# Top-1 expert rows moved by indirect DMA instead of one-hot matrix products, with loads, fills, maxima and statistics moved in a macaron block

**Profile.** One profiled execution on the slowest core, in us unless ns is written; L12 is line 12 of the kernel. 1 busy time (PEld: TensorE's weight loads), 2 busy tenths in 40 slices (PEclk: granted clock), 3 DMA queues, 4 the chain that ended last, 5 costly groups with the idle time before them and its releaser, 6 DMA issues. The chain is left out here.

```text
span 2029.4 us, 34154 instructions
## 1 busy us (share of the span) xinstructions
PE 1844.6 (91%) x14452; PEld 780.7 (38%) x14452; DVE 1179.7 (58%) x1672; ACT 1185.5 (58%) x1379; POOL 44.7 (2%) x43
## 2 busy tenths in 40 slices
PE   2987999989888398979999999999999999999968
PEld 1862222222222186643333333333333333333336
DVE  5572222222212557747677777767676777768766
ACT  1318999999999321355555555555555555555532
POOL 2002000000000200010000000000000000000000
PEclk7999999999999699989999999999999999999979
DMA  5000000000000000100000000000000000000000
GB/s 139 1 1 2 1 1 1 1 1 1 1 1 1 1 1 16 28 1 1 1 2 1 1 1 1 2 1 2 1 1 2 1 2 1 1 1 1 1 2 21
DMA packets 21070, 12.58 MB, mean 6 GB/s; under 512 B 10928, under 2 KB 18736, under 8 KB 20912
## 3 DMA queue, kind: packets, MB, share of 16 engines
q1 hardware_dynamic: 20912, 10.32, 2.1%
HBM read 9.27 MB, written 1.05 MB: 5 GB/s over the span
## 5 line engine op out<-in xcount | busy, mean ns | idle before, releaser
L1350 ACT ACTIVATE s_a_probs<-banks 128x1024 f32<-128x1024 f32 x512 | 524.3, 1024 | 426.3 <-PE banks L1448 426.3
L1448 PE MATMUL banks<-s_a_q_rows,s_a_k_rows 64*64 64x512 f32 x4096 | 534.7, 592 | 2.1 <-PEq L1172 1.8
L1475 PE MATMUL banks<-s_a_probs,s_a_values 64*64 64x512 f32 x4096 | 532.8, 591 | 0.7 <-DVE s_a_weighted L1391 0.7
L1418 DVE TENSOR_TENSOR s_a_part_sum<-s_a_probs,s_a_part_sum 128x1024 f32<-128x1024 f32 x384 | 453.2, 1222 | 78.6 <-ACT s_a_probs L1350 78.6
L948 ACT ACTIVATE s_a_probs<-banks 128x1024 f32<-128x1024 f32 x512 | 475.3, 1072 | 19.6 <-PE banks L1033 19.6
L1054 PE MATMUL banks<-s_a_probs,s_a_v_strip 128*32 128x512 f32 x2048 | 274.0, 607 | 0.3 <-ACT s_a_probs L948 0.3
L1475 PEld LDWEIGHTS banks<-s_a_probs,s_a_values 64*64 64x64 f32 x4096 | 153.6, 133 | 288.5 <-issue 265.3
L1448 PEld LDWEIGHTS banks<-s_a_q_rows,s_a_k_rows 64*64 64x64 f32 x4096 | 150.3, 133 | 260.4 <-issue 248.6
L1033 PE MATMUL banks<-s_a_q_rows,s_a_k_rows 32*128 32x512 f32 x1024 | 131.0, 498 | 59.5 <-ACT s_a_probs L948 48.4
L1395 DVE RECIPROCAL s_a_inverse<-banks 128x512 f32<-128x512 f32 x32 | 107.4, 3358 | 90.3 <-PE banks L1488 90.3
L1033 PEld LDWEIGHTS banks<-s_a_q_rows,s_a_k_rows 32*128 32x128 f32 x1024 | 49.4, 182 | 274.4 <-ACT s_a_probs L948 267.4
(11 more groups left out here) (356 smaller groups left out, 1616.4 us busy)
## 6 DMA issues: line engine op xcount, KB each, us to landing
t_w_all<-in_L_ffn_w_dram SPq DMA_DIRECT2D x1, 2048.0 KB, 9.0
x_tokens<-in_L_attn_x_dram SPq DMA_DIRECT2D x4, 256.0 KB, 4.0
t_w_all<-in_L_ffn_w_dram SPq DMA_DIRECT2D x2, 512.0 KB, 5.9
out_dram<-x_tokens SPq DMA_DIRECT2D x4, 256.0 KB, 2.3
t_b_all<-in_L_ffn_b_dram SPq DMA_DIRECT2D x1, 512.0 KB, 8.1
a_w_all<-in_L_attn_Wq_dram SPq DMA_DIRECT2D x1, 512.0 KB, 4.4
a_w_all<-in_L_attn_Wk_dram SPq DMA_DIRECT2D x1, 512.0 KB, 6.7
a_w_all<-in_L_attn_Wv_dram SPq DMA_DIRECT2D x1, 512.0 KB, 8.3
```

The lines of the kernel that those rows point to most:

```text
L1350: nc.scalar.activation(probs[:, n % PROBS, :, :], ps[:, bank:bank + 2, :], ACT.Exp, scale=SCALE)\
L1418: nc.vector.tensor_tensor(part_sum[:, j % 2, :, :], probs[:, (it * NT + j) % PROBS, :, :], other, ALU.add)\
L1448: ins = nc.tensor.matmul(ps[half(c), bank, :], k_rows[half(s), par, kt * P + D * c:kt * P + D * (c + 1)], q_rows[half(s), it % 2, :], star ...
L1475: last = nc.tensor.matmul(ps[half(s), ACC + r, :], values[half(r), pair % 2, j, half(s)], probs[half(r), n % PROBS, s, :], start=(j == 0), ...
```

**Starting point.**

| | before |
|---|---|
| time, median of 3 runs | 2029.5 us |
| profiled execution: its own time, span | 2031.11 us, 2029.4 us |
| TensorE busy | 1844.6 us (91%) |
| VectorE busy | 1179.7 us (58%) |
| ScalarE busy | 1185.5 us (58%) |
| GpSimd busy | 44.7 us (2%) |
| mean granted TensorE clock | 0.97 of full speed |
| one-hot products of stage a's dispatch, TensorE busy | 19.2 + 18.3 us |
| one-hot products of stage a's return, TensorE busy | 25.5 + 25.0 us |
| 16 statistics at the start of stage a, VectorE | 3.19 us |

**Task.**

```python
x = x + 0.5 * top1_moe(layernorm(x))          # stage a
x = x + attention_16_heads_of_8(layernorm(x)) # "small" attention, stage a0
x = x + 0.5 * top1_moe(layernorm(x))          # stage b, same weights as a
x = x + 0.5 * top2_moe(layernorm(x))          # stage c
x = x + attention_16_heads_of_64(layernorm(x))# "wide" attention, stage a1
x = x + 0.5 * top2_moe(layernorm(x))          # stage d, same weights as c

def top1_moe(x):                              # 8 experts, 128 -> 512 -> 128
    gates = softmax(x @ wg)                   # [2048, 8]
    idx = argmax(gates)
    mask = one_hot(idx)
    place = cumsum(mask, axis=0) - 1          # place of a token within its expert
    mask = mask * (place < 256)               # capacity: later tokens are dropped
    dispatched[e, c] = the token with expert e and place c, or zeros
    h = gelu(dispatched @ w1 + b1)
    expert_out = h @ w2 + b2
    out[token] = gate * expert_out[its expert, its place], zero for a dropped token
```

**Patch.** Stage a and stage b no longer build one-hot matrices. A buffer of 2048 rows in device memory is cleared by one DMA; GpSimd then issues 16 indirect DMAs, one for each tile, which scatter the 128 normalised rows to their slots (dropped tokens carry an index out of bounds and are skipped). SyncE loads the buffer back in four chunks, TensorE transposes the tiles, and the experts run as before. Each expert's rows are stored to a second buffer, and 16 indirect DMAs gather the rows of the tokens, from which VectorE updates them.

The weight loads other than the two expert matrices are issued in the second block of stage a, no longer in the first, and the wide attention's loads in the second block of stage c. The zeros and ones of the small attention's value strips are written in stage a. The maxima of the bounds are taken by a TensorE product with the identity and a VectorE reduction. The statistics that stages b and d begin with are taken within the attentions, after the last updates.

```diff
-def moe_top1(k, tag, loads=None, x_loaded=None):
+def moe_top1(k, tag, loads=None, x_loaded=None, has_stats=False, idle=None):
+    slot_rows = nc.dram_tensor(f"t1_slot_rows_{tag}", (S, M), F32, kind="Internal").ap()
+    expert_rows = nc.dram_tensor(f"t1_expert_rows_{tag}", (S, M), F32, kind="Internal").ap()
+    NOWHERE = 2 * S - 1
...
         def fill():
+            nc.gpsimd.memset(token_rows[:], 0.0).then_inc(rows_zero, 1)
             nc.gpsimd.memset(mask[:, :, 0], 0.0)
-            nc.gpsimd.iota(slot_iota[:], [[1, S]], base=0, channel_multiplier=0, ...)
+        def clear_slots(k, sp):
+            sp.wait_ge(rows_zero, 1)
+            sp.dma_start(slot_rows.rearrange("(t p) m -> p t m", p=P), token_rows[:]).then_inc(slots_zero, 16)
+            if tag == "a":
+                load_expert_weights(k, sp)
...
+        @block.sync
+        def _(sp):
+            if loads:
+                loads(k, sp)
+            sp.wait_ge(scattered, NT * 16)
+            for c in range(NCH):
+                sp.dma_start(xd[:, c * TPC:(c + 1) * TPC, :], slots_of(slot_rows, c)).then_inc(xd_loaded[c], 16)
+            for e in range(E):
+                sp.wait_ge(eo_ready, e + 1)
+                sp.dma_start(expert_rows.rearrange("(t p) m -> p t m", p=P)[:, 2 * e:2 * e + 2, :],
+                             eo[:, 2 * e:2 * e + 2, :]).then_inc(stored, 16)
         @block.gpsimd
         def _(pool):
+            pool.wait_ge(slots_zero, 16)
             pool.wait_ge(slot_ready, 1)
+            for t in range(NT):
+                nc.gpsimd.indirect_dma_start(slot_rows[:, :], bass.IndirectOffsetOnAxis(slot_index[:, t:t + 1], 0),
+                                             xn[:, t, :], None, bounds_check=S - 1, oob_is_err=False)\
+                    .then_inc(scattered, 16)
+            if idle:
+                idle()
+            pool.wait_ge(rows_zero, 1)
+            pool.wait_ge(stored, E * 16)
+            for t in range(NT):
+                nc.gpsimd.indirect_dma_start(token_rows[:, t, :], None, expert_rows[:, :],
+                                             bass.IndirectOffsetOnAxis(slot_index[:, t:t + 1], 0),
+                                             bounds_check=S - 1, oob_is_err=False).then_inc(returned[t // TPC], 16)
...
+            for c in range(NCH):
+                dve.wait_ge(returned[c], TPC * 16)
+                for t in range(c * TPC, (c + 1) * TPC):
                     last = nc.vector.scalar_tensor_tensor(
-                        out=k.x[:, t, :], in0=ps[:, 4 + c, i * P:(i + 1) * P], scalar=half_gate[:, t:t + 1],
+                        out=k.x[:, t, :], in0=token_rows[:, t, :], scalar=half_gate[:, t:t + 1],
                         in1=k.x[:, t, :], op0=ALU.mult, op1=ALU.add)
...
+            turn(0)
+            turn(1)
+            pe.wait_ge(k.t1_loaded, 64)
             up(0)
-            for e in range(E):
+            up(1)
+            turn(2)
+            turn(3)
+            down(0)
+            for e in range(1, E):
...
-                pool.wait_ge(most_ready, 1)
-                nc.gpsimd.partition_all_reduce(norm[:, 5:6], norm[:, 4:5], P, RMAX).then_inc(reduced, 1)
...
+                pe.wait_ge(most_ready, 1)
+                nc.tensor.matmul(ps[0:1, 1, P:2 * P], norm[:, 4:5], k.ident[:], start=True, stop=True)\
+                    .then_inc(turned_norms, 1)
...
+                if it >= NI - NCH:
+                    dve.wait_ge(x_added, it + 1)
+                    for t in range(qc * TPC, (qc + 1) * TPC):
+                        nc.vector.bn_stats(k.stats[:, t, :], k.x[:, t, :])
```

More of the change, by code:

```diff
@@ L94, in __init__, with fill_value_strips @@
         self.a1_loaded = nc.alloc_semaphore("a1_weights_loaded")
+    def fill_value_strips(self):
+        pool = self.nc.gpsimd
+        pool.memset(self.v_strip[:], 0.0).then_inc(self.strip_zero, 1)
+        pool.wait_ge(self.strip_zero, 1)
+        pool.memset(self.v_strip[:, :, :, 8], 1.0).then_inc(self.strip_zero, 1)
     def place_attention_weights(self, ctx):
@@ L312, in moe_top1 @@
         mask = sb("t1_mask", [P, E, NT + 1], BF16)
-        slot_iota = sb("t1_slot_iota", [P, S])
+        token_rows = sb("t1_token_rows", [P, NT, M])
+        rows_zero, slots_zero = sem("t1_rows_zero"), sem("t1_slots_zero")
         def fill():
+            nc.gpsimd.memset(token_rows[:], 0.0).then_inc(rows_zero, 1)
             nc.gpsimd.memset(mask[:, :, 0], 0.0)
-            nc.gpsimd.iota(slot_iota[:], [[1, S]], base=0, channel_multiplier=0, allow_small_or_imprecise_dtypes=True)
-        layernorm(k, xn, tag, k.t1_wg, (k.gate_loaded, 16), loads, x_loaded=x_loaded, fill=fill)
+        def clear_slots(k, sp):
[3 more added lines that the diff above has]
+                load_expert_weights(k, sp)
+        layernorm(k, xn, tag, k.t1_wg, (k.gate_loaded, 16), clear_slots, has_stats=has_stats, x_loaded=x_loaded, fill=fill)
         w1, w2, b1, b2 = k.t1_w1, k.t1_w2, k.t1_b1, k.t1_b2
-        xn_hi = sb("t1_xn_hi", [P, NT, M], F32R)
-        xn_lo = sb("t1_xn_lo", [P, NT, M], F32R)
         shifted = sb("t1_shifted", [P, NT, E])
@@ L330, in moe_top1 @@
         own_base = sb("t1_own_base", [P, E, NT])
[L331 to L337, removed]
+        xd = sb("t1_dispatched_rows", [P, NT, M])
         xdT = sb("t1_dispatched", [M, S])
@@ L341, in moe_top1 @@
         eo = sb("t1_expert_rows", [P, NT, M])
[L342 to L345, removed]
+        (row_max, row_sum, best_ex, r_sum, gate, best_rank, cnt_own, base_own, keep, slot, half_gate) = [
+            stat[:, i, :] for i in range(11)]
         dve_step = sem("t1_dve_step")
@@ L354, in moe_top1 @@
+        scattered, stored = sem("t1_scattered"), sem("t1_stored")
+        xd_loaded = [sem(f"t1_xd_loaded{c}") for c in range(NCH)]
+        returned = [sem(f"t1_returned{c}") for c in range(NCH)]
+        turned, xd_ready = sem("t1_turned"), sem("t1_xd_ready")
         up_done, hidden_ready, down_done = sem("t1_up_done"), sem("t1_hidden_ready"), sem("t1_down_done")
-        eo_ready, back, back_ready, tokens_back = (sem("t1_eo_ready"), sem("t1_back"), sem("t1_back_ready"),
-                                                   sem("t1_tokens_back"))
+        eo_ready = sem("t1_eo_ready")
@@ L357, in moe_top1, with slots_of @@
         block = ctx.enter_context(nc.Block())
+        def slots_of(rows, c):
+            return rows.rearrange("(t p) m -> p t m", p=P)[:, c * TPC:(c + 1) * TPC, :]
+        @block.sync
[9 more added lines that the diff above has]
+                             eo[:, 2 * e:2 * e + 2, :]).then_inc(stored, 16)
@@ L359, in _ @@
         @block.gpsimd
         def _(pool):
[L361 to L365, removed]
-            pool.wait_ge(slot_ready, 1)
-            nc.gpsimd.tensor_tensor(slot_diag[:], k.ident[:].unsqueeze(1).to_broadcast([P, NT, P]),
-                                    broadcast_last(slot_kept, P), ALU.mult).then_inc(diag_ready, 1)
+            pool.wait_ge(slots_zero, 16)
@@ L374, in _ @@
             for c in range(NCH):
[L375 to L381, removed]
+                act.wait_ge(turned, c + 1)
                 nc.scalar.activation(xdT[:, c * CH:(c + 1) * CH], ps[:, 4 + c, :], ACT.Copy).then_inc(xd_ready, 1)
@@ L434, in _ @@
             link(nc.vector.tensor_tensor(slot, cnt_own, base_own, ALU.add))
[L436 to L444, removed]
@@ L446, in expert_out @@
-            def expert_out(e):
+            link(nc.vector.scalar_tensor_tensor(out=slot, in0=slot, scalar=-float(NOWHERE), in1=keep, op0=ALU.add,
+                                                op1=ALU.mult))
+            nc.vector.tensor_scalar(slot_index[:], slot, float(NOWHERE), None, ALU.add).then_inc(slot_ready, 1)
+            link(nc.vector.tensor_reduce(row_sum, ex[:], X_AXIS, ALU.add))
+            link(nc.vector.reciprocal(r_sum, row_sum))
+            link(nc.vector.tensor_tensor(gate, best_ex, r_sum, ALU.mult))
@@ L448, in expert_out @@
+            link(nc.vector.tensor_scalar(half_gate, gate, 0.5, None, ALU.mult))
+            for e in range(E):
                 dve.wait_ge(down_done, e + 1)
                 rows = ps[:, 4 + e % 4, 0:2 * M].rearrange("p (t m) -> p t m", m=M)
[L450 to L471, removed]
+                nc.vector.tensor_tensor(eo[:, 2 * e:2 * e + 2, :], rows, b2[:, e:e + 1, :].to_broadcast([P, 2, M]),
+                                        ALU.add).then_inc(eo_ready, 1)
+            for c in range(NCH):
+                dve.wait_ge(returned[c], TPC * 16)
+                for t in range(c * TPC, (c + 1) * TPC):
                     last = nc.vector.scalar_tensor_tensor(
-                        out=k.x[:, t, :], in0=ps[:, 4 + c, i * P:(i + 1) * P], scalar=half_gate[:, t:t + 1],
+                        out=k.x[:, t, :], in0=token_rows[:, t, :], scalar=half_gate[:, t:t + 1],
@@ L498, in _, with turn @@
                 .then_inc(counts_ready, 1)
[L500 to L505, removed]
```

(81 more changed lines are left out.)

41 lines of the change are left out of this document (15 added, 26 removed).

**Predicted.** One chain through six stages was taken to set the end, mostly improvable in the two Top-1 stages. 2029.5 less 27 (Top-1 stages) and 17 (smaller terms) gave 1985.5 us, shaded to 1990, range 1968 to 2024.

**Outcome.**

| | before | after |
|---|---|---|
| median (lowest to highest), us | 2029.39 (2029.22 to 2031.55) | 1980.05 (1976.31 to 1981.29) |
| span of the profiled execution, us | 2029.4 | 1979.6 |

A forecast was written before the change was run, and what follows sets the result against it.

The forecast's parts named there:

- The forecast's sum, 1985.5 us: Whole kernel: 2029.5 us less 27 for both Top-1 stages and 17 for the smaller terms, before shading.
- The transfers: Both Top-1 stages: 16 indirect transfers per pass, issued serially by GpSimd at 1.2 us each, 19 us per pass.
- 27 us for the dispatch and 26 us for the return: Top-1 passes after the change: issue plus 8 us at dispatch, 7 us at return; 7 and 9 us saved.
- the old dispatch at 34 us: First Top-1 stage before the change: from slot numbers (40.7 us) to the dispatch's last selection matrix (74.8 us).
- The clock after a pause: Start of the experts: TensorE, idle before, begins at granted clock 0.50 rather than 0.98, losing 2.5 us.
- The loads issued later: First Top-1's expert stage no longer waits for the issue of weight loads, 7.8 us before its first reduction.
- The maximum of the bound: Attention preparations: the small one's 5.6 us wait for GpSimd's maximum goes, saving 3 us; the wide one saves 1.5 us.
- Statistics inside the attentions: Both attentions: taking the statistics inside them saves perhaps 2.5 us twice.
- The shading to 1990 us: Whole kernel: the sum of 1985.5 us raised to 1990 because transfers in series might add uncounted receipts.

**Why the prediction was right.**

The main cause of the outcome is the one forecast. Indirect transfers in place of the one-hot products, with the shorter numbering that came with them, brought 31.2 us: with the one-hot products put back and all other parts of the change kept, and GpSimd's fill of the value strips held until the rows were gathered, the kernel took 2011.23 us instead of 1980.05. The other parts together brought 19.6 us (2030.84 to 2011.23). The forecast's sum, 1985.5 us, lies only 5.5 us above the measured time, and that closeness is partly luck: gains that weren't in it outweighed terms that fell short.

- **The transfers: right in mechanism, and right in net only because two errors cancelled.** The forecast was a pass set by GpSimd's issue of 16 transfers at an estimated 1.2 us, 27 us for the dispatch and 26 us for the return, and 13.5 us net per Top-1 stage. No row of the kernel before priced the 1.2 us; the issues stood 1.28 and 1.30 us apart, and the passes took 27.3 and 27.2 us in stage a. That issue sets the pass was shown for the return by gathering only half of each row: 27.33 us, 27.25 with whole rows. The Trainium skill ("DMA: Bandwidth & Descriptors", the anatomy of the SWDGE path) has a fit by which a 64 KB transfer would take an estimated 2.15 us, and calls descriptor generation small. The landing of 2.3 to 2.5 us agrees roughly, but here it is GpSimd's part, 16 in a row, that the engines wait for. Net, stage a gained 13.0 us between the slot numbers and the updated tokens, and stage b 12.8.
- **What cancelled in the dispatch.** The forecast took the last selection matrix to end at 74.8 us and put the old dispatch at 34 us. There is one more, written until 76.71 us, and the first expert product began at 79.19 us, so the old dispatch was 38.5 us and the change took 11.2 us off it, not 7. Against that the forecast set 2.5 us for a slow clock at the start of the experts, and the experts lost 5.8 us in stage a and 6.8 us in stage b. About 3 us of that is a wait that wasn't in the sum: TensorE stands 3.62 us for ScalarE's first hidden rows, 0.56 us before, because ScalarE copies the last dispatched rows first, and TensorE transposes those only after the first products of two experts. This is read from the trace and the program; another order wasn't tried.
- **115 us less TensorE work, 49 us less time.** In the two passes TensorE's products gave way to a wait. TensorE stands 26.9 us for the scattered rows in stage a, and VectorE 18.9 us for the gathered ones. The forecast priced this as a replacement of one wait by another, and that held.
- **The clock after a pause: the sign right, the place partly wrong.** TensorE did idle at a granted clock of 0.50, and the first sixteen products of the experts took 4.80 us for 3.69. After the 3.62 us wait the clock was down again (0.52 from 61 to 63 us), and the next sixteen took 3.56 us for 2.05; together 2.6 us in stage a, as forecast. Another loss wasn't foreseen: the small attention's preparation ran its first 13 us at 0.50 and took 26.07 us. In two kernels with the same pause, one with an all-reduce in the wide attention and one with extra GpSimd arithmetic, it had 0.70 and 0.69 and took 23.59 and 23.58 us; in a third, with half of each row gathered, it had 0.50 and took 25.98 us. So the pause alone doesn't explain it, and what decides when the clock rises stays open. Dummy products on TensorE in the pauses gave 1977.82 us, 2.2 less but inside the spread of 1976.31 to 1981.29; they ended 3.7 us before the rows came, and the experts still began at 0.50, so they don't settle it either.
- **The loads issued later: 7.8 us forecast, 6.8 measured** as the idle time before the expert block's first reduction (7.78 to 1.01 us); 0.9 us of it came back as waiting elsewhere.
- **The maximum of the bound.** For the small attention 3 us were forecast. The wait of 5.6 us for GpSimd's maximum is gone, and where the clock was 0.69 to 0.70 the preparation shrank from 26.72 (at 0.66) to 23.6 us, 3.1 us less. In the profiled execution of the changed kernel, at 0.50, 2.5 us of that were lost again. The maximum isn't shown to be the only cause: the change also moved a GpSimd fill of 6.92 us out of this preparation, and in the kernel before the all-reduce began 5.82 us after that fill had ended. Neither move was tried alone. For the wide attention 1.5 us were forecast and nothing came: VectorE waited 1.60 us for GpSimd's maximum before, and 1.62 us for TensorE's product after, and in both kernels ScalarE's copies of the values ended that block about 2 us later than the bound.
- **Statistics inside the attentions: 2.5 us twice, as forecast.** The separate step of about 2.5 us is gone after each attention; in the small one 0.8 us of it was lost inside the attention.
- **Two gains weren't in the sum.** The start: with no all-reduce left in the program, the statistics begin at 4.33 us instead of 10.59, 6.3 us earlier. With a single all-reduce back in the wide attention, some 840 us later, they began at 11.10 us. A row that hinted at it, 7.83 us of idle GpSimd time before its first iota, was in the trace before. And the numbering of the slots shrank from 9.86 to 5.94 us in stage a and from 9.87 to 5.95 us in stage b, where 0.4 us of it was lost in the layernorm ahead: GpSimd no longer subtracts beside it, and four operations on the gate moved behind it. Putting arithmetic on GpSimd back beside it made it 8.00 us.
- **The shading to 1990 us was the step that failed.** The unshaded sum was 1985.5 us. It was raised because transfers in series might add receipts not counted, but the passes took 27.3 and 27.2 us for the 27 and 26 forecast, and the terms left out were gains. Those are 6.3 us at the start and 7.4 us of numbering, 13.7 in all. Against them the segments fell short of the forecast by 1.2 us in the passes, 2.0 in the loads, 2.3 and 1.8 in the two bounds and 0.9 in the statistics, 8.2 in all. The difference is the 5.5 us by which the kernel ended under the sum.

**What to carry to other kernels.**

Price a pass of indirect DMAs by GpSimd's issues (about 1.3 us for each 128 rows here), plus one landing, and not by bytes; what it takes off TensorE's busy time isn't what it takes off the end (115 us and 49 us here). Follow the new pass into the work behind it: the order of ScalarE's and TensorE's programs at the start of the experts goes with 3 us more waiting in each Top-1 stage here. Look at the idle time ahead of the first instructions of each engine: an all-reduce on GpSimd late in a program can be paid for at its start. When work moves to or from GpSimd, look at VectorE's neighbours in time: subtractions on GpSimd cost the numbering 2.1 us, and a fill beside two one-hot matrices cost them 7.2 us, with VectorE's own instructions the same.

**What the runs showed of the hardware.**

- **An all-reduce on GpSimd delays the program's start.** In the kernel before, GpSimd stood 7.83 us before its first iota, and 8.33 us with one all-reduce kept in the wide attention; without any it didn't wait. Ahead of the small attention's all-reduce itself stood another 5.82 us in the kernel before. The Trainium skill ("GPSIMD Engine Reference", "Instruction dispatch") tells of about 6 us without a visible instruction at the first call of a freshly loaded kernel; the 5.82 us agree with that. Here the start waits too, although the all-reduce comes hundreds of microseconds later.
- **GpSimd slows VectorE by operand form.** Beside GpSimd's subtractions VectorE's operations with two SBUF operands went from 0.29 to 0.92 and 1.01 us; a reduction with one kept 0.29. Not each was hit: in the kernel before, the second of these two took 0.28 us although subtractions ran from 33.01 to 38.25 us. Two large one-hots, 1.29 us each when GpSimd was idle, took 5.87 us beside a GpSimd multiplication, and 13.09 us when a GpSimd fill of 6.93 us followed it at once. The Trainium skill ("SBUF — State Buffer", "Who interferes with whom") has both: two-operand VectorE operations contend with GpSimd instructions that read SBUF, and single-operand ones in a fast mode with any GpSimd instruction. The trace agrees, but for that one operation.
- **An indirect DMA of 128 rows costs GpSimd the same with whole and with half rows**: 0.97 us for a scatter of 512-byte rows, 1.00 us for a gather, 1.01 us for a gather of 256-byte rows, each with 0.30 us to the next.
- **The granted clock differed between profiled executions in one and the same stage**: 0.50, 0.64, 0.69 and 0.70 over the first 13 us of the small attention's preparation, and the preparation took 2.2 to 2.5 us less at the higher ones, also where TensorE had paused alike. Each kernel has one profiled execution, so this may differ from execution to execution and not from kernel to kernel: of the changed kernel's four runs the fastest, 1976.31 us, had a mean granted clock of 0.952, the other three 0.949 and 1979.79 to 1981.29 us. Why isn't settled.
